# GpSimd's product of key 0's exponentials and values for block 0, issued in the fill of the attention stage

## The edit

The product of `gpart` becomes a function, `key0_part`. For block 0 of the first body it is called once in the fill, after the maximum over all partitions and the two small memsets and before `bodies(step)`; slot 6 of the first body leaves it out. All other blocks issue it in the slots where they did. Its waits and its signal are the same.

```diff
@@ -1135,19 +1135,24 @@
             nc.gpsimd.tensor_tensor(rs[:, which, p:p + 1], ss[:, which, p:p + 1], b["minus_half"][:, 0:1], ALU.pow)\
                 .then_inc(s["rstd_done", which], 1)
 
+        def key0_part(i, k):
+
+            n, p = i * BODY + k, k % 2
+            after(pool, "eg_done", i * RING + k // BF + 1)
+            after(pool, "osum_done", n - 1)
+            nc.gpsimd.tensor_tensor(
+                gpart[:, p], v0_all[:, :, :],
+                eglob[:, k // BF % RING, k % BF, :].rearrange("p (h a) -> p h a", a=1).broadcast_to([P, H, DV]),
+                ALU.mult).then_inc(s["gp_done"], 1)
+
         def step(slot, i, first, last):
             base = i * BODY
             for which, offset in enumerate((S_RT1, S_RT2, S_RT3)):
                 if (k := at(slot, offset, first, last)) is not None:
                     rstd(k, i, which)
             if (k := at(slot, S_T1, first, last)) is not None:
-                n, p = base + k, k % 2
-                after(pool, "eg_done", i * RING + k // BF + 1)
-                after(pool, "osum_done", n - 1)
-                nc.gpsimd.tensor_tensor(
-                    gpart[:, p], v0_all[:, :, :],
-                    eglob[:, k // BF % RING, k % BF, :].rearrange("p (h a) -> p h a", a=1).broadcast_to([P, H, DV]),
-                    ALU.mult).then_inc(s["gp_done"], 1)
+                if not (first and k == 0):
+                    key0_part(i, k)
             if main(slot):
                 k, g = main(slot)
                 n = base + k
@@ -1171,6 +1176,7 @@
         stage1_stored(pool, b)
         for tile in (att, yff):
             nc.gpsimd.memset(tile[:, :, D:D + 1], (EPS * D) ** 0.5).then_inc(s["eps_set"], 1)
+        key0_part(0, 0)
         bodies(step)
 
 
```

## The program it belongs to

```python
q = (x @ Wq + bq).reshape(B, S, H, Dh)          # x here is layernorm(x)
k = (x @ Wk + bk).reshape(B, S, H, Dh)
v = (x @ Wv + bv).reshape(B, S, H, Dh)
scores = jnp.einsum('bqhd,bkhd->bhqk', q, k) * scale
allowed = (jnp.abs(i - j) <= WINDOW) | row_global[:, None] | row_global[None, :]   # WINDOW 64, key 0 global
attn = jax.nn.softmax(jnp.where(allowed, scores, -jnp.inf), axis=-1)
out = jnp.einsum('bhqk,bkhd->bqhd', attn, v).reshape(B, S, D) @ Wo + bo
x = x + layernorm(out)
x = x + layernorm(real(ifft(fft(layernorm(x)) @ w)) + bias)
```

## Where the time went without the edit

| what | value |
|---|---|
| time, median of 3 runs | 486.18 us (485.96 to 486.48) |
| profiled execution, its own time | 490.63 us |
| profiled execution, span | 488.8 us |
| TensorE busy | 436.1 us (89%) |
| VectorE busy | 363.1 us (74%) |
| GpSimd busy | 290.9 us (59%) |
| ScalarE busy | 264.3 us (54%) |
| mean granted TensorE clock | 0.94 |

### One profiled run, no edit

The page is one execution under the profiler, slowest core; times in us unless marked ns, Lnnn a source line. Parts: engine busy times, 40 slices in busy tenths (PEclk is TensorE's granted clock), DMA queues, the critical chain, the costliest instruction groups (busy, mean ns, idle before and its releaser), DMA issues.

```text
span 488.8 us, 14612 instructions
## 1 busy us (share of the span) xinstructions
PE 436.1 (89%) x5610; PEld 285.1 (58%) x5610; DVE 363.1 (74%) x757; ACT 264.3 (54%) x614; POOL 290.9 (59%) x426
## 2 busy tenths in 40 slices
PE   3889999799455768999999999999999999999994
PEld 2655555455232445666666666666666666667752
DVE  7687776465766436789898898897898888985654
ACT  1255555445000353666676666666666766678832
POOL 6024444234200336777877877786778778789933
PEclk9999999799675586999999999999999999999998
DMA  6618799978699837397896796895976967327201
GB/s 221 165 46 246 233 231 308 309 222 214 187 169 185 155 65 104 97 169 132 162 185 137 137 167 160 156 159 140 185 135 155 171 140 139 106 68 239 93 19 36
DMA packets 86088, 77.59 MB, mean 159 GB/s; under 512 B 8835, under 2 KB 82948, under 8 KB 86020
## 3 DMA queue, kind: packets, MB, share of 16 engines
q1 hardware_dynamic: 80164, 70.73, 64.9%
q10 hardware_dynamic: 5856, 5.94, 6.2%
HBM read 54.81 MB, written 21.57 MB: 156 GB/s over the span
## 4 chain that ended last, share of the span: by engine, by line
PE 57%; POOL 5%; DVE 5%; issue 5%; ACT 0%; POOLq 0%; DVEq 0%; ACTq 0%
PE psV L818 12%; PE psB L805 12%; PE psA L775 7%; PE psY L896 6%; PE psY L856 5%; PE psA L782 3%; PE psT L863 3%; DVE nmax L925 2%; PE psX L846 2%; POOL prob L1157 2%; PE psX L871 2%; POOL rs L1135 2%; POOL prob L1161 2%; PE psX L907 1%; PE psA L880 1%
## 5 line engine op out<-in xcount | busy, mean ns | idle before, releaser
L1089 ACT ACTIVATE prob<-psB 128x512 f32<-128x512 f32 x256 | 139.1, 595 | 88.6 <-PE psB L805 88.3
L925 DVE TENSOR_REDUCE nmax<-psA 128x4 f32<-128x768 f32 x120 | 114.2, 952 | 33.4 <-PE psA L782 31.1
L1157 POOL TENSOR_SCALAR_AFFINE_SELECT prob<-prob 128x512 f32<-128x512 f32 x128 | 82.7, 646 | 88.9 <-ACT prob L1089 87.2
L1161 POOL TENSOR_SCALAR_AFFINE_SELECT prob<-prob 128x512 f32<-128x512 f32 x128 | 89.2, 697 | 0.0
L818 PE MATMUL psV<-prob,v_st 128*17 128x128 f32 x2048 | 82.1, 279 | 6.9 <-POOL prob L1161 6.9
L805 PE MATMUL psB<-q_st,k_st 113*128 113x128 bf16 (+1 forms) x1024 | 81.5, 224 | 0.8 <-issue 0.8
L805 PEld LDWEIGHTS psB<-q_st,k_st 113*128 113x128 bf16 (+1 forms) x1024 | 60.4, 99 | 21.3 <-issue 18.0
L430 POOL TENSOR_TENSOR part<-left,part 128x1024 bf16<-128x1024 f32 x16 | 34.1, 2128 | 51.6 <-DVE part L357 51.6
L1135 POOL TENSOR_TENSOR rs<-ss,minus_half 128x1 f32<-128x1 f32 x99 | 53.8, 555 | 13.3 <-DVE ss L1036 12.2
L775 PE MATMUL psA<-k_st,q_st 49*64 49x192 bf16 x960 | 45.6, 264 | 15.3 <-DVE nmax L925 7.5
L818 PEld LDWEIGHTS psV<-prob,v_st 128*17 128x17 f32 x2048 | 45.4, 97 | 21.1 <-POOL prob L1161 7.5
(11 more groups left out here) (150 smaller groups left out, 678.7 us busy)
## 6 DMA issues: line engine op xcount, KB each, us to landing
k_st<-k_parts SPq DMA_DIRECT2D x26, 288.0 KB
v_st<-v_rows SPq DMA_DIRECT2D x16, 408.0 KB, 7.2
q_parts<-part SPq DMA_DIRECT2D x16, 384.0 KB, 3.7
k_parts<-part SPq DMA_DIRECT2D x8, 768.0 KB, 3.9
q_st<-q_parts SPq DMA_DIRECT2D x26, 192.0 KB
k_st<-k_parts SPq DMA_DIRECT2D x26, 192.0 KB
v_rows<-vrow SPq DMA_DIRECT2D x8, 544.0 KB, 5.7
xin<-in_L_attn_x SPq DMA_DIRECT2D x33, 128.0 KB, 5.8
```

Of the source, the lines that this page charges most:

```text
L925: nc.vector.tensor_reduce(out=nmax[:, fp, j, :].rearrange("p (a h) -> p a h", a=2)[:, :, 2 * g:2 * g + 2], in_=psum[:, :, 0:2 * AW].rearra ...
L1089: nc.scalar.activation(prob[:, g, 2 * (u % 2):2 * (u % 2) + 2, :, :].rearrange("p h t n -> p (h t n)"), b["psB"][u % 2][:, :], ACT.Exp).th ...
L1157: nc.gpsimd.affine_select(out=prob[:, g, :, 0, :], in_=prob[:, g, :, 0, :], pattern=[[0, 4], [-1, P]], compare_op=ALU.is_ge, fill=0.0, bas ...
L1161: nc.gpsimd.affine_select(out=prob[:, g, :, 1, :], in_=prob[:, g, :, 1, :], pattern=[[0, 4], [1, P]], compare_op=ALU.is_ge, fill=0.0, base ...
```

## A guess before measuring

TensorE bounds the bodies. Two slots taking 13.3 us should cost about 4.5 to 5.3, so 8.0 to 8.8 us go; taking 7.9, 486.2 minus 7.9 is 478.3 us, range 476.8 to 480.6.

## Measured

Change in run time: -1.5%.

| kernel | median | range | runs |
|---|---|---|---|
| before | 486.33 us | 485.96 to 487.43 | 4 |
| changed | 479.40 us | 478.67 to 480.00 | 4 |

The ratio is 0.9853 (95% interval 0.9832 to 0.9874): 6.9 us less by the medians. In a second, later comparison the same two kernels took 487.40 and 478.42 us, a ratio of 0.9822 (0.9779 to 0.9864). The changed kernel is faster in both, by 7 to 9 us.

The account below looks back on a forecast made before the run.

Parts of the forecast that it names:

- The idle time ahead of the product: Ahead of the first `gpart` product at 183.41 us, GpSimd stood idle for 7.40 us with nothing to wait for but "issue".
- the other thing like it: The maximum over all partitions, with 5.80 us of "issue" ahead of it on GpSimd.
- The change puts that product behind the maximum: The first `gpart` product, at 183.41 us before, is placed behind the maximum over all partitions; no separate size given.
- The hole gives 6.2 of these; the rest is the clock: Of 8.0 to 8.8 us saved over two TensorE slots, 6.2 are the hole, the rest the clock, 0.53 from 180 to 190 us.
- The 4.5 to 5.3 us for two slots: What two TensorE slots of this kind cost at full clock, set against 13.3 us from 178.04 to 191.35 us.
- VectorE's shifts may hold some of it back: VectorE's shifts fall into the same slots and may hold back some of the gain; no size given.
- The gain lasts to the end: TensorE is full after the hole, so the gain, taken as 7.9 us, lasts to the kernel's end.
- The chance of 0.03 for a slower kernel: For the whole kernel: chance 0.03 of slower, beside 0.94 for faster and 0.03 for the same.

## Afterwards

### Why the prediction was right

The main cause: GpSimd stands idle ahead of the first product behind the maximum over all partitions, for 7.40 us in the kernel before. There, that product was block 0's `gpart` in slot 6, in the middle of the selects that TensorE waits for; TensorE stood idle for 6.2 us. Moving the product into the fill (the work ahead of the first block) moved the pause there, where GpSimd has over 20 us to spare. That the maximum brings the pause on, and that its place makes the time, is shown: with a product of one column put in the fill and `gpart` left where it was the kernel took 478.6 us; with `gpart` early but ahead of the maximum 485.5 us, and the hole stood at the next product; with the maximum left out 477.8 us; the kernel before took 487.4 us beside them. What fills the pause is not shown: the traces have a row for a change of configuration (`MODIFY_POOL_CONFIG`) in GpSimd's queue ahead of each one, at 176.1 us for the product at 183.41 us, and nothing of GpSimd between the two.

- The idle time ahead of the product, and that ahead of the maximum as "the other thing like it": the two belong together. A second maximum and a small product, put into slot 6 of the changed kernel, cost 5.79 and 7.54 us of idle GpSimd and 14.5 us of time, so both pauses came again where the same pair had run before.
- "The change puts that product behind the maximum", into the fill: there was room for the pause there. The rows of before have 20.96 us between the start of key 0's exponentials at 144.00 us and the first select at 164.96 us. In the changed kernel the queue's row for the change of configuration stands at 135.8 us, behind the small memsets and before the exponentials are there, and the product starts at 142.94 us, 18.46 us ahead of the first select.
- "The hole gives 6.2 of these; the rest is the clock", 8.0 to 8.8 us together: right by the traces. The 6.2 us are the wait of the earlier trace rows; in the changed kernel TensorE doesn't wait for GpSimd in those two slots. The 4.5 to 5.3 us for two slots was the author's estimate, with no rows named for it; the trace shows 5.04 us. The two slots around the hole went from 13.31 to 5.04 us, 8.27 less, of which 6.24 are the wait and 2.03 the rest, mostly matmuls that ran at a lower granted clock (0.53 from 180 to 190 us before, 1.00 after). 1.57 of this rest lie in the slot behind the hole, in which TensorE did not wait for GpSimd at all.
- "VectorE's shifts may hold some of it back": not seen. The one wait of TensorE for VectorE in those two slots is 0.43 us, and the same 0.43 us stand in later slots too (at 185.64 and 197.68 us).
- "The gain lasts to the end": right for the bodies as far as the traces show, and the weakest point in size. The forecast was 7.9 us less; the runs gave 6.9 us less by the medians (the interval of the ratio is 6.1 to 8.2 us), and a second comparison 9.0 us (6.6 to 10.8). The traces of before and after show no loss in the bodies: from the start of slot 10 to the last product of values it is 274.70 us before (191.35 to 466.05) and 274.52 us after (179.31 to 453.83; 273.97 us in a second profile). The changed kernel then takes 0.92 us more for the last 23 us, where the granted clock is 0.85 against 0.90 and TensorE's last four matmuls take 2.07 against 1.40 us. In the kernel with a one-column product in the fill these four take 1.13 us, and with the early product ahead of the maximum, where the time was not gained, 2.08 us; so the end scatters whether or not the hole is there. The whole way from slot 10 to the end is 297.45 us before, 298.19 and 297.42 us in two profiles of the changed kernel, and 295.8 us with the one-column product. These traces can't tell whether 1 or 2 us are given back.
- The chance of 0.03 for a slower kernel: it did not come. In the fill the pause was 7.15 us with the DMA engines at a mean share of 1.12; in the body of the kernel before it was 7.40 us at 0.52. TensorE's own unexplained pause in the fill, 6.07 us before, was 5.79 us after, and 4.69 us in the second profile of the changed kernel.

### What to carry to other kernels

When GpSimd stands idle for 6 to 8 us with nothing to wait for ("issue"), look in its queue's rows for a change of configuration (`MODIFY_POOL_CONFIG`), and look at what kind of instruction ran before: here the product paused for 7.40 us where the maximum over all partitions had run before it, and not at all where it had not. That maximum cost a pause of 5.8 to 6.0 us (once 8.7) ahead of it and another of 6.9 to 7.5 us ahead of the first product behind it. Put that product, even one of a single column, where GpSimd has time to spare, or do without the maximum. Add to such a hole what TensorE loses behind it at the lower clock, here 2.0 us on a wait of 6.2 us.

### What the runs showed of the hardware that was not expected

- The pause behind the maximum is longer than the one ahead of it: 6.89 to 7.54 us of idle time ahead of the first product, seven times in six traces, against 5.79 to 6.01 us ahead of the maximum in six of the same seven. The seventh, in the kernel with the one-column product in the fill, was 8.71 us, with the queue's row 8.7 us ahead of the maximum (129.5 to 138.18 us); nothing there shows why.
- The pause did not wait for the operands of the product behind it. In the changed kernel the queue's row stands at 135.8 us, 4.9 us before ScalarE even starts the exponentials that the product reads (140.71 us), and the product starts 2.0 us after they are written (140.94 us), so most of the 7.15 us of pause ran beside that wait.
- The pause was nearly as long at a low as at a high share of the DMA engines. Ahead of the maximum it was 5.95 us with them at a mean share of 0.97 (changed kernel, fill) and 5.79 us at 0.39 (the second maximum, in the body); ahead of the ordinary product 7.15 us at 1.12 and 7.40 us at 0.52. The 8.71 us above stood at 1.01.
- Selects and memsets ran behind the maximum without the pause: in the kernel before, 12 selects and two memsets ran between the maximum and the product, at about 0.64 and 0.10 us each, and the pause came only with the product.
- A row for a change of configuration is no pause by itself. In the kernel without the maximum it stands at the first select, which starts at 161.85 us, 0.05 us behind it:

```profile
L1157 POOLq MODIFY_POOL_CONFIG  x2: 11/11/11, 161.8 to 161.8; - x2
```
